# First attention: the negative maxima reach the score banks of four of nine key tiles by a ScalarE copy

## The chip, the cores and the metric

The kernel runs on one core of a Trainium2 chip. A core has TensorE (PE in the rows; PEld is its weight load), VectorE (DVE), ScalarE (ACT), GpSimd (POOL), and SyncE (SP), which here only issues DMA transfers. They run side by side and meet through semaphores. SBUF is the on-chip memory of 128 partitions; PSUM holds the banks into which TensorE accumulates. The metric is the device time of one execution in microseconds; lower is better.

## The reference, cut to what matters

Two transformer layers over x (2 batches of 1024 tokens, width 256) and a context of 77 tokens. The change touches only the first attention. Its queries are the 1024 tokens of x, its keys are the same 1024 tokens and the 77 of the context, with 16 heads of 64:

```python
def _L0_xattn_ref(x, latents, mask, g1, b1, g2, b2, Wq, Wkv, Wout):
    xn = layer_norm(x, g1, b1)
    ln_lat = layer_norm(latents, g2, b2)
    q = ln_lat @ Wq
    kv = jnp.concatenate([xn, ln_lat], axis=1) @ Wkv
    k, v = jnp.split(kv, 2, axis=-1)
    ...
    weight = jnp.einsum('bhld,bhnd->bhln', q * scale, k * scale)
    weight = jnp.where(full_mask[:, None, None, :], weight, neg)
    weight = jax.nn.softmax(weight.astype(jnp.float32), axis=-1).astype(q.dtype)
    out = jnp.einsum('bhln,bhnd->bhld', weight, v)
    out = out.transpose(0, 2, 1, 3).reshape(b, l, heads * dim_head)
    return out @ Wout
...
x = x + _L0_xattn_ref(ctx_1024, _layernorm(x, axis=-1), ...)
x = x + _L0_ffn_ref(_layernorm(x, axis=-1), ...)
x = x + _L1_xattn_ref(_layernorm(x, axis=-1), ctx_1024, ctx_1024, ...)
x = x + _L1_ffn_ref(_layernorm(x, axis=-1), ...)
```

The softmax subtracts each query's largest score before the exponential, and that subtraction is what the change does in another way.

## The kernel before, in words

The whole of `attention_phase` is cut into units. A unit is one pair of heads and 512 queries (`TB`) of one batch. There are 8 pairs of heads and 4 units in each (`UNITS`; j = 0, 1 for batch 0, j = 2, 3 for batch 1), 32 units in all, in a hardware loop over the pairs with the four units written out.

In a unit the keys go by in nine tiles t = 0 to 8, eight of 128 keys and one of 77. Scores are kept transposed, keys on the partitions and queries along them, so that the probabilities feed the next product as they are. For one tile TensorE computes the scores of both heads into one of two double banks `att_sc` (`scores`, L834). Values are split in a high and a low part, and so a tile takes three products for each head (high by high, high by low, low by high). A fourth product, of `att_onesr` (all ones) with `att_qm`, adds the negative maximum of each query: row 0 and row 64 of `att_qm` hold the 512 negative maxima of the one and the other head, its other rows are zero. The instructions for the two heads use different rows of the array; the rows of the trace show such a pair as x2. ScalarE then writes the exponentials from `att_sc` to one of six buffers `att_probs` (L655; L657 for the last tile, with the mask as bias). TensorE multiplies them with `att_v` into `att_po` (`values`, L846), and GpSimd adds the tiles up in `att_acc` for the sum of the softmax (L602, L607). Tile t + 2 uses the bank of tile t: TensorE may write it when the exponentials of t are done (`pe.wait_ge(exp_done, g + 1)`, L876).

Side jobs are woven into this. They belong to the next unit or the last one, and use three banks `att_side` in turn. `max` and `cmax` are the products from which VectorE takes the next unit's maxima (L711, L714); `k` and `q` project the next keys and queries, which ScalarE copies (L631) and VectorE splits (L747); `turn` transposes the negative maxima to a row (L811, L725); `sum`, `inv` and `out` finish the unit before. After `turn` SyncE moves the row into `att_qm` with two small transfers (L553), and the next unit's scores begin with a wait for them (`pe.wait_ge(row_in, ...)`, L914).

Nothing but `unit_order` (L444) sets the order. The same list is walked by every engine, each taking its own jobs from it. It has three stretches:

- s0 to s4 with ten `max` jobs between them (and a `k` job where j is even), then `sum` and values 0 to 3;
- `inv`, s5, two `max`, s6, two `max`, a `k` job where j is even, s7, two `max`, values 4 to 6;
- the two `cmax`, s8, `turn`, `out` and `q` jobs, values 7 and 8.

The queue of values is reloaded by SyncE at the end of units 1 and 3 of a pair (`load_values`, L544).

Of the kernel before, what the change touches and what calls it, by code (L numbers as in the profile page):

```python
# [6 lines left out]
ACT = mybir.ActivationFunctionType  # L7
# [11 lines left out]
P = 128  # L19
# [7 lines left out]
TB = 512  # L27
# [30 lines left out]
def f32(ap):  # L58

    return ap.bitcast(F32)  # L60
# [81 lines left out]
H0, DH = 16, 64  # L142
INNER = H0 * DH
NKT = S // P + 1
# [286 lines left out]
UNITS = 4  # L431
# [5 lines left out]

SIDE = ("max", "cmax", "q", "k", "turn", "sum", "inv", "out")  # L440
PAIRED = ("max", "cmax", "out")

# [12 lines left out]
def attention_phase(nc, wraw, wrest, par_in, wout, mask, mask_cols, yh, yl, ctx_h, ctx_l, v_dram, x, ident):  # L455
    orders = [unit_order(j) for j in range(UNITS)]
    plan = [[job for job in order if job[0] in SIDE] for order in orders]
    flat = [job for unit in plan for job in unit]
    JOBS = len(flat)
# [4 lines left out]
    PRO = len(prologue)  # L464
# [6 lines left out]
    PRO_SPLITS = sum(kind in "qk" for kind, _ in prologue)  # L471

    pro_splits = [n for n, (kind, _) in enumerate(prologue) if kind in "qk"]

    def user_before(n):
# [4 lines left out]
    with ExitStack() as stack:  # L480
        al = Alloc(nc, stack, "att")
# [7 lines left out]
        qh, ql, qm = ([al.sb(f"{n}{s}", [P, TB], F32R) for s in range(2)] for n in ("qh", "ql", "qm"))  # L489
# [8 lines left out]
        o_sum = al.sb("o_sum", [P, 2 * P])  # L498
        ones = al.sb("ones", [P, QUARTER])
        onesr = al.sb("onesr", [P, P], F32R)  # L500
        mx = al.sb("mx", [P, 8, 3])
        negmax = al.sb("negmax", [P, 8])
        maxrow = al.sb("maxrow", [8, P], F32R)
# [5 lines left out]
        sc = [al.ps(f"sc{i}", [P, 2, TB]) for i in range(2)]  # L509
# [14 lines left out]
        high_done = al.sem("high_done")  # L524
        negmax_done = al.sem("negmax_done")
        row_in = al.sem("row_in")
        sc_ready = al.sem("sc_ready")
        exp_done = al.sem("exp_done")
        pv_done = al.sem("pv_done")
# [9 lines left out]
        @block.sync  # L539
        def _(sp):  # L540
            sp.dma_start(keep_u[:, :, :], mask.unsqueeze(0).to_broadcast([P, B, C])).then_inc(mask_in, 16)
            sp.dma_start(mcol_u[0:C, :], mask_cols).then_inc(mask_in, 16)

            def load_values(b, pair):  # L544
                rows = v_dram[b * (NKT - 1):(b + 1) * (NKT - 1), :, ds(pair * P, P)]
                sp.dma_start(v[b][:, 0:NKT - 1, :], rows.rearrange("t p n -> p t n")).then_inc(v_in[b], 16)
                sp.dma_start(v[b][0:C, NKT - 1, :], v_dram[NT + b, 0:C, ds(pair * P, P)]).then_inc(v_in[b], 16)

            def row_of_maxima(n, slot):

                sp.wait_ge(side_done, n + 1)
                for h in range(2):
                    sp.dma_start(f32(qm[slot][h * DH:h * DH + 1, :]).rearrange("o (t p) -> o t p", p=P),  # L553
                                 f32(maxrow[4 * h:4 * h + 4, :])).then_inc(row_in, 16)

            load_values(0, 0)
            load_values(1, 0)
            sp.dma_start(wo[:, :, :], wout.rearrange("(n p) d -> p n d", p=P)).then_inc(wo_in, 16)
            sp.wait_ge(qm_zero, 2)
            row_of_maxima(PRO - 2, 0)  # L560

            def pair(p, last):
                n = 0
                for j in range(UNITS):
                    for kind, i in plan[j]:
                        if kind == "turn":
                            row_of_maxima(p * JOBS + (PRO + n), (j + 1) % 2)
                        n += 1
                    if j % 2 and not last:

                        sp.wait_ge(pv_done, (p * UNITS + j + 1) * NKT + PSLOTS)
                        load_values(j // 2, p + 1)

            with sp.Fori(0, PAIRS - 1) as p:
                pair(p, False)
            pair(PAIRS - 1, True)
            sp.wait_ge(row_in, (PAIRS * UNITS + 1) * 32)

# [31 lines left out]
        @block.scalar  # L610
        def _(act):

            act.sem_inc(exp_done, 2)
            act.sem_inc(o_copied, 1)
            act.wait_ge(par_in, 16 * 4)

            def weights(p):


                for dst, src in ((wh, wraw), (wl, f32(wrest[:, :, :, :]))):  # L620
                    for s in range(2):
                        last = nc.scalar.activation(dst[:, :, s, :], src[:, :, s, ds(p * P, P)], ACT.Copy,  # L622
                                                    scale=0.125 if s == 0 else 1.0)
                last.then_inc(wh_done, 1)

            def high(kind, i, n, bank, kslot):

                act.wait_ge(side_ready, n + 1)
                w = CP if (kind, i) == ("k", 2) else TB
                dst = qh[i % 2][:, :] if kind == "q" else kh[kslot][:, i * TB:i * TB + w]  # L630
                nc.scalar.activation(dst, side[bank][:, 0:w], ACT.Copy).then_inc(high_done, 1)  # L631

            weights(0)
            for n in pro_splits:
                high(*prologue[n], n, n % SIDE_BANKS, 0)
            act.wait_ge(init_pool, 1)
            act.wait_ge(wo_in, 16)
            act.wait_ge(init_dve, 2)

            with act.Fori(0, PAIRS) as p:  # L640
                for j in range(UNITS):
                    u = p * UNITS + j
                    n = first_job[j]

                    def exponentials(t):
                        g = u * NKT + t
                        rows = P if t < NKT - 1 else C
                        act.wait_ge(sc_ready, g + 1)

                        act.wait_ge(pv_done, g + 1)  # L650
                        act.wait_ge(acc_done, g + 1)
                        src = sc[(j * NKT + t) % 2][0:rows, :, :]
                        dst = probs[(j * NKT + t) % PSLOTS][0:rows, :, :]
                        if t < NKT - 1:
                            nc.scalar.activation(dst, src, ACT.Exp).then_inc(exp_done, 1)  # L655
                        else:
                            nc.scalar.activation(dst, src, ACT.Exp, bias=mcol[0:C, j // 2:j // 2 + 1]).then_inc(exp_done, 1)  # L657

                    for kind, i in orders[j]:
                        if kind == "s":  # L660
                            exponentials(i)
                            if j == 1 and i == 1:

                                act.wait_ge(side_ready, p * JOBS + (PRO + last_out[0] + 1))
                                nc.scalar.activation(wop[:, :].unsqueeze(1), wo[:, ds(p, 1), :], ACT.Copy).then_inc(wop_done, 1)
                            if j == 2 and i == 1:
                                act.wait_ge(side_done, p * JOBS + (PRO + first_job[2]))
                                weights(p + 1)
                        elif kind in "qk":
                            high(kind, i, p * JOBS + (PRO + n), n % SIDE_BANKS, (j // 2 + 1) % 2)  # L670
                        n += kind in SIDE

                    act.wait_ge(pv_done, u * NKT + (NKT + PSLOTS))

                    act.wait_ge(side_ready, p * JOBS + (PRO + last_out[j] + 1))
                    nc.scalar.activation(o_raw[:, :], po[:, :], ACT.Copy).then_inc(o_copied, 1)

        @block.vector
        def _(dve):
# [74 lines left out]
            with dve.Fori(0, PAIRS) as p:  # L754
                n = h = 0
                for j in range(UNITS):
                    u = p * UNITS + j
                    was = (j - 1) % UNITS
                    for kind, i in orders[j]:
                        if kind not in SIDE:  # L760
                            continue
# [15 lines left out]
        def _(pe):  # L777
# [56 lines left out]
            def scores(j, t):  # L834
                rows = P if t < NKT - 1 else CP - 1
                dst = sc[(j * NKT + t) % 2]
                k_h, k_l, q_h, q_l, q_m = kh[j // 2], kl[j // 2], qh[j % 2], ql[j % 2], qm[j % 2]
                keys = slice(t * P, t * P + rows)
                terms = ((k_h, keys, q_h), (k_h, keys, q_l), (k_l, keys, q_h), (onesr, slice(0, rows), q_m))
                for m, (kk, cols, qq) in enumerate(terms):  # L840
                    for h in range(2):
                        last = pe.matmul(dst[0:rows, h, :], kk[rows_of[h], cols], qq[rows_of[h], :],  # L842
                                         start=(m == 0), stop=(m == 3))
                last.then_inc(sc_ready, 1)

            def values(j, t):  # L846
# [21 lines left out]
            with pe.Fori(0, PAIRS) as p:  # L868
                n = 0
                for j in range(UNITS):  # L870
                    u = p * UNITS + j

                    def scores_of(t):
                        g = u * NKT + t

                        pe.wait_ge(exp_done, g + 1)  # L876
                        scores(j, t)


# [1461 lines left out]
```

## Time and profile before

| | before |
|---|---|
| median of 3 runs | 1567.43 us |
| lowest, highest | 1566.54, 1572.8 us |
| the profiled execution | 1561.22 us |
| its span, first to last instruction | 1559.4 us |
| TensorE busy | 1329.7 us (85%) |
| VectorE busy | 976.3 us (63%) |
| GpSimd busy | 709.2 us (45%) |
| ScalarE busy | 677.7 us (43%) |

A row of a group shows line, engine, operation, what is written and read with its shape, the count, then the busy time in us and the mean of one in ns, then the idle time of the engine ahead of it and what ended that. Matmuls are pipelined: they overlap, so that the distance from one start to the next is what one costs, and not its duration. Rows of a timeline begin with the start in us and the duration in us.

### The profile page before, as it was taken

The page shows a single profiled execution, that of the slowest core. Times are in us where ns is not written, and L with a number is a line of the kernel's source. Part 1 is how long each engine was busy: PE and PEld are TensorE (multiplying, and loading weights), DVE is VectorE, ACT ScalarE, POOL GpSimd, SP SyncE. Part 2 cuts the span into 40 slices and gives each one's busy share as a digit, 9 for nine tenths or more (in the row PEclk, how much of TensorE's full clock was granted, in tenths as well). Part 3 has the DMA queues.
Part 4 walks back from the last instruction along what each step waited for, and adds up shares of the span by engine and source line. Part 5 has one row for each costly group of instructions (what it writes and reads, how often), then busy time and mean ns, then how long its engine had stood idle before and what let it go on. Part 6 is the DMA issues. An engine that isn't in the chain of part 4 may idle for free. (4 is left out here: it accounts for less than half of the span.)

```text
span 1559.4 us, 24540 instructions
## 1 busy us (share of the span) xinstructions
PE 1329.7 (85%) x8338; PEld 822.5 (53%) x8349; DVE 976.3 (63%) x1750; ACT 677.7 (43%) x898; POOL 709.2 (45%) x323
## 2 busy tenths in 40 slices
PE   5969999999999999999999999979997676689008
PEld 4645555555555555555555555547665454468008
DVE  5265565566656656556556556573886789466884
ACT  5224343444443443444434334335554533347653
POOL 3316667577576675676676666632001322100100
PEclk9969999999999999999999999989998988799559
DMA  5420000000000000000000000032002000000001
GB/s 201 178 57 1 16 15 0 15 15 0 15 15 0 15 15 14 1 15 15 0 15 15 0 17 1 1 107 75 1 1 94 1 1 1 1 0 0 0 0 55
DMA packets 38122, 38.49 MB, mean 25 GB/s; under 512 B 2606, under 2 KB 34714, under 8 KB 38068
## 3 DMA queue, kind: packets, MB, share of 16 engines
q1 hardware_dynamic: 38068, 37.75, 7.4%
q8 instruction: 36, 0.59, 0.2%
q14 instruction: 18, 0.15, 0.0%
HBM read 26.49 MB, written 11.12 MB: 24 GB/s over the span
## 5 line engine op out<-in xcount | busy, mean ns | idle before, releaser
L607 POOL TENSOR_TENSOR att_acc<-att_acc,att_probs 128x1024 f32<-128x1024 f32 (+1 forms) x224 | 531.3, 2372 | 85.9 <-ACT att_probs L655 45.7
L711 DVE TENSOR_REDUCE att_mx<-att_side 128x1 f32<-128x512 f32 x528 | 338.9, 686 | 88.0 <-PE att_side L801 86.9
L655 ACT ACTIVATE att_probs<-att_sc 128x1024 f32<-128x1024 f32 x256 | 261.8, 1025 | 227.7 <-PE att_sc L842 218.8
L850 PE MATMUL att_po<-att_probs,att_v 128*64 128x512 f32 (+1 forms) x1152 | 268.4, 601 | 0.0
L602 POOL TENSOR_TENSOR att_acc<-att_probs 128x1024 f32<-128x1024 f32 x32 | 76.6, 2392 | 244.6 <-ACT att_probs L655 244.6
L850 PEld LDWEIGHTS att_po<-att_probs,att_v 128*64 128x64 f32 (+1 forms) x1152 | 74.2, 136 | 143.1 <-issue 133.3
L737 DVE SCALAR_TENSOR_TENSOR res_x<-att_side,att_o_inv,res_x 128x256 f32<-128x256 f32 x264 | 115.6, 479 | 35.5 <-PE att_side L830 25.2
L842 PE MATMUL att_sc<-att_qh,att_kh 64*128 64x512 f32 (+1 forms) x576 | 126.6, 434 | 7.3 <-ACT att_probs L655 2.8
L801 PE MATMUL att_side<-att_kh,att_qh 64*128 64x512 f32 x528 | 123.1, 462 | 6.6 <-DVE att_mx L711 5.4
L842 PE MATMUL att_sc<-att_qh,att_kl 64*128 64x512 f32 (+1 forms) x576 | 115.9, 397 | 0.0
L842 PE MATMUL att_sc<-att_qm,att_onesr 64*128 64x512 f32 (+1 forms) x576 | 115.2, 393 | 0.0
L842 PE MATMUL att_sc<-att_ql,att_kh 64*128 64x512 f32 (+1 forms) x576 | 114.8, 393 | 0.0
L2246 PE MATMUL ffn_pm<-ffn_wt_h,res_yh 128*128 128x256 f32 x96 | 28.1, 293 | 74.1 <-DVE res_yl L2193 74.1
L657 ACT ACTIVATE att_probs<-att_sc,att_mcol 77x1024 f32<-77x1024 f32 x32 | 35.5, 1109 | 112.9 <-PE att_sc L842 112.9
L830 PE MATMUL att_side<-att_wop,att_o_raw 64*128 64x256 f32 x528 | 80.0, 397 | 5.1 <-DVE res_x L737 3.7
L842 PEld LDWEIGHTS att_sc<-att_qh,att_kh 64*128 64x128 f32 (+1 forms) x576 | 53.6, 181 | 55.5 <-issue 47.2
L801 PEld LDWEIGHTS att_side<-att_kh,att_qh 64*128 64x128 f32 x528 | 50.5, 187 | 58.3 <-DVE att_mx L711 52.3
L1983 POOL PARTITION_ALL_REDUCE ffn_scale<-ffn_peak x5 | 2.2, 435 | 159.3 <-DVE ffn_peak L2113 127.9
L797 PE MATMUL att_side<-res_yh,att_wh 128*128 128x512 f32 x136 | 62.2, 457 | 14.5 <-ACT att_wl L622 8.4
L1549 POOL TENSOR_TENSOR nar_pr<-nar_pr,nar_tot 128x1232 f32<-128x1232 f32 x16 | 36.0, 2247 | 83.6 <-DVE nar_tot L1710 83.6
L1147 ACT ACTIVATE moe_hidden<-moe_pup 128x512 bf16<-128x512 f32 (+1 forms) x96 | 50.0, 594 | 46.9 <-PE moe_pup L1384 46.9
L731 DVE RECIPROCAL att_o_inv<-att_side 128x8 f32<-128x8 f32 x33 | 6.8, 207 | 101.3 <-PE att_side L824 101.3
(313 smaller groups left out, 2427.9 us busy)
## 6 DMA issues: line engine op xcount, KB each, us to landing
v_scratch<-val_vs SPq DMA_DIRECT2D x16, 512.0 KB
att_v<-v_scratch SPq DMA_DIRECT2D x16, 512.0 KB
moe_raw<-w_upT SPq DMA_DIRECT2D x2, 1408.0 KB
res_x<-x SPq DMA_DIRECT2D x4, 512.0 KB, 6.8
moe_raw<-w_downT SPq DMA_DIRECT2D x2, 1024.0 KB, 6.5
out<-res_x SPq DMA_DIRECT2D x4, 512.0 KB, 2.9
att_qm<-att_maxrow SPq DMA_DIRECT2D x66, 2.0 KB
wv_raw<-L_xattn_Wkv SPq DMA_DIRECT2D x1, 1024.0 KB
```

The costliest lines, as they stand in the source:

```text
L602: nc.gpsimd.tensor_tensor(a[:, :, :], probs[(j * NKT) % PSLOTS][:, :, :], slot[:, :, :], ALU.add).then_inc(acc_done, 2)
L607: nc.gpsimd.tensor_tensor(a[0:rows, :, :], a[0:rows, :, :], slot[0:rows, :, :], ALU.add).then_inc(acc_done, 1)
L655: nc.scalar.activation(dst, src, ACT.Exp).then_inc(exp_done, 1)
L711: nc.vector.tensor_reduce(mx[:, 4 * head + tile, half:half + 1], bank[:, :], AX.X, ALU.max).then_inc(side_done, 1)
L737: last = nc.vector.scalar_tensor_tensor(out=x[:, tile + at, :], in0=bank[:, at * D:(at + 1) * D], scalar=o_inv[:, 4 * head + local + at:4 ...
L797: last = pe.matmul(bank[:, 0:w], wt[:, k, s, :], rhs, start=(m == 0), stop=(m == 5))
L801: last = pe.matmul(bank[:, :], qh[unit % 2][rows, tile * P:(tile + 1) * P], kh[kslot][rows, half * TB:(half + 1) * TB], start=True, stop=True)
L830: last = pe.matmul(bank[:, tile * D:(tile + 1) * D], o_raw[rows, local * P:(local + 1) * P], wop[rows, :], start=(tile == 0), stop=True, s ...
L842: last = pe.matmul(dst[0:rows, h, :], kk[rows_of[h], cols], qq[rows_of[h], :], start=(m == 0), stop=(m == 3))
L850: last = pe.matmul(po[rows_of[h], :], v[j // 2][0:rows, t, rows_of[h]], pr[0:rows, h, :], start=(t == 0), stop=(t == NKT - 1), skip_group_ ...
L1147: nc.scalar.activation(hidden[n % 2][0:HR[i], i, :], pup[i][0:HR[i], :], ACT.Relu).then_inc(relu_done, 1)
L1549: nc.gpsimd.tensor_tensor(p, p, tot[n % 2][:, :].unsqueeze(2).to_broadcast([P, H1, C]), ALU.mult).then_inc(norm_done, 1)
```

## The change

For tiles 5 to 8 (`LAID` = 5) the fourth product is left out. SyncE, after the row of maxima is in `att_qm`, lays it out over all 128 partitions in a new tensor `att_mlaid` (128 x 2 x 512), with one transfer for each head, whose source is one row of `att_qm` read 128 times. ScalarE, after the exponentials of tile t, copies `att_mlaid` into the same double bank for tile t + 2, and TensorE's three products accumulate on that. TensorE waits for the copy (`laid`) where it waited for the exponentials.

```diff
+LAID = 5
...
+        mlaid = al.sb("mlaid", [P, 2, TB])
...
-            def row_of_maxima(n, slot):
+            def row_of_maxima(n, slot, units, last):
 
                 sp.wait_ge(side_done, n + 1)
                 for h in range(2):
                     sp.dma_start(f32(qm[slot][h * DH:h * DH + 1, :]).rearrange("o (t p) -> o t p", p=P),
                                  f32(maxrow[4 * h:4 * h + 4, :])).then_inc(row_in, 16)
+                if last:
+                    return
+                sp.wait_ge(row_in, units * 32)
+                for h in range(2):
+                    sp.dma_start(mlaid[:, h, :], f32(qm[slot][h * DH:h * DH + 1, :]).unsqueeze(1).to_broadcast([1, P, TB])
+                                 ).then_inc(mlaid_in, 16)
...
                             nc.scalar.activation(dst, src, ACT.Exp, bias=mcol[0:C, j // 2:j // 2 + 1]).then_inc(exp_done, 1)
+                        if LAID <= t + 2 < NKT:
+
+                            if t + 2 == LAID:
+                                act.wait_ge(mlaid_in, u * 32 + 32)
+                            act.wait_ge(exp_done, g + 1 + 2)
+                            nc.scalar.activation(sc[(j * NKT + t) % 2][:, :, :], mlaid[:, :, :], ACT.Copy).then_inc(laid, 1)
...
-                terms = ((k_h, keys, q_h), (k_h, keys, q_l), (k_l, keys, q_h), (onesr, slice(0, rows), q_m))
+                terms = [(k_h, keys, q_h), (k_h, keys, q_l), (k_l, keys, q_h)]
+                if t < LAID:
+                    terms.append((onesr, slice(0, rows), q_m))
                 for m, (kk, cols, qq) in enumerate(terms):
                     for h in range(2):
                         last = pe.matmul(dst[0:rows, h, :], kk[rows_of[h], cols], qq[rows_of[h], :],
-                                         start=(m == 0), stop=(m == 3))
+                                         start=(m == 0 and t < LAID), stop=(m == len(terms) - 1),
+                                         skip_group_check=(t >= LAID))
...
-                        pe.wait_ge(exp_done, g + 1)
+                        if t < LAID:
+                            pe.wait_ge(exp_done, g + 1)
+                        else:
+                            pe.wait_ge(laid, u * (NKT - LAID) + (t - LAID + 1))
                         scores(j, t)
```

SyncE, from the row of maxima that unit 1 of a pair makes to the loads of the values, before (L553 is the row, L546 and L547 the values, ISA a wait):

```order
L551 REGISTER_ALU
L553 DMA att_qm<-att_maxrow 1x4x128 x2
L571 ISA
L546 ISA
L546 DMA att_v<-v_scratch 128x8x128
```

and now (L558 is the row, L566 the two new transfers, L551 the values):

```order
L556 REGISTER_ALU
L558 DMA att_qm<-att_maxrow 1x4x128 x2
L564 ISA
L566 DMA att_mlaid<-att_qm 128x1x512 x2
L585 ISA
L551 ISA
L551 DMA att_v<-v_scratch 128x8x128
```

Between the row and the values there are now a wait for the row's arrival and two transfers that write 128 x 512 numbers each.

ScalarE in unit 1, exponentials 3 to 7, before (L655 an exponential, the register row ahead of it sets up its wait):

```order
L648 REGISTER_ALU
L655 ACTIVATE att_probs<-att_sc 128x1024
L648 REGISTER_ALU
L655 ACTIVATE att_probs<-att_sc 128x1024
L648 REGISTER_ALU
L655 ACTIVATE att_probs<-att_sc 128x1024
L648 REGISTER_ALU
L655 ACTIVATE att_probs<-att_sc 128x1024
L648 REGISTER_ALU
L655 ACTIVATE att_probs<-att_sc 128x1024
```

and now (L670 an exponential, L676 the wait for `att_mlaid`, L678 a copy into the bank), from exponential 3 to exponential 6:

```order
L670 ACTIVATE att_probs<-att_sc 128x1024
L676 ISA
L677 REGISTER_ALU
L678 ACTIVATE att_sc<-att_mlaid 128x1024
L663 REGISTER_ALU
L670 ACTIVATE att_probs<-att_sc 128x1024
L677 REGISTER_ALU
L678 ACTIVATE att_sc<-att_mlaid 128x1024
L670 ACTIVATE att_probs<-att_sc 128x1024
L677 REGISTER_ALU
L678 ACTIVATE att_sc<-att_mlaid 128x1024
L670 ACTIVATE att_probs<-att_sc 128x1024
```

A copy now stands between any two exponentials from 3 to 7, and the first of these copies stands behind the wait for the new transfers, with exponential 4 queued behind it.

## Rows read from the trace of the kernel before

**Rows 1.** The page: busy us (share of the span) and instructions.

```profile
PE 1329.7 (85%) x8338; PEld 822.5 (53%) x8349; DVE 976.3 (63%) x1750; ACT 677.7 (43%) x898; POOL 709.2 (45%) x323
```

**Rows 2.** A stretch: length; busy PE, PEld, DVE, ACT, POOL; clock, DMA share, GB/s.

```profile
500.00:600.00 100.00, 96.65 (x609) 53.72 (x610) 60.96 (x117) 43.09 (x52) 62.98 (x27) 1.00 0.04 11
```

**Rows 3.** The page, costliest groups: the fourth product.

```profile
L842 PE MATMUL att_sc<-att_qm,att_onesr 64*128 64x512 f32 (+1 forms) x576 | 115.2, 393 | 0.0
```

**Rows 4.** Groups by line, shapes apart: ScalarE's copy of half a double bank.

```profile
L676 ACT ACTIVATE att_o_raw<-att_po 128x512 f32<-128x512 f32 x32 | 19.1, 598 | 83.7 <-PE att_po L850 83.7
```

**Rows 5.** Timeline, unit j = 3, TensorE from tile 5 to tile 7.

```profile
548.73 0.50 PE L842 MATMUL att_sc<-att_qh,att_kh 64*128 64x512 f32 x2
...
549.29 0.40 PE L842 MATMUL att_sc<-att_qh,att_kl 64*128 64x512 f32 x2
549.53 0.39 PE L842 MATMUL att_sc<-att_qm,att_onesr 64*128 64x512 f32 x2
...
549.99 0.39 PE L842 MATMUL att_sc<-att_qh,att_kh 64*128 64x512 f32 x2
...
551.27 0.40 PE L842 MATMUL att_sc<-att_qh,att_kh 64*128 64x512 f32 x2
```

**Rows 6.** Timeline, unit j = 2 before it, TensorE, starts of tiles 5, 6 and 7.

```profile
520.31 0.51 PE L842 MATMUL att_sc<-att_qh,att_kh 64*128 64x512 f32 x2
...
521.57 0.39 PE L842 MATMUL att_sc<-att_qh,att_kh 64*128 64x512 f32 x2
...
524.70 0.50 PE L842 MATMUL att_sc<-att_qh,att_kh 64*128 64x512 f32 x2
```

**Rows 7.** Timeline, ScalarE: two exponentials back to back; exponential 3 of unit j = 3.

```profile
507.87 2.19 ACT L655 ACTIVATE att_probs<-att_sc 128x1024 f32<-128x1024 f32 x2 [0.44 <-PE att_sc L842]
...
542.43 1.03 ACT L655 ACTIVATE att_probs<-att_sc 128x1024 f32<-128x1024 f32 x1 [0.25 <-PE att_sc L842]
```

**Rows 8.** Timeline, SyncE: the rows of maxima, and a load of the values.

```profile
500.91 1.21 SPq L553 DMA_DIRECT2D att_qm<-att_maxrow  x2
506.91 0.39 SPq L546 DMA_DIRECT2D att_v<-v_scratch  x1
...
531.31 1.24 SPq L553 DMA_DIRECT2D att_qm<-att_maxrow  x2
...
557.90 1.21 SPq L553 DMA_DIRECT2D att_qm<-att_maxrow  x2
```

**Rows 9.** Stretches, same columns as rows 2: DMA rates, the last two columns.

```profile
12.00:14.00 2.00, 0.23 (x2) 0.00 (x0) 1.68 (x8) 0.65 (x2) 0.00 (x0) 1.00 1.00 399
507.50:508.00 0.50, 0.50 (x8) 0.41 (x6) 0.00 (x0) 0.14 (x1) 0.00 (x0) 1.00 0.02 5
508.00:509.00 1.00, 1.00 (x12) 0.62 (x10) 0.91 (x2) 0.89 (x1) 0.00 (x0) 1.00 0.78 179
533.00:533.50 0.50, 0.50 (x2) 0.43 (x3) 0.50 (x2) 0.17 (x1) 0.50 (x1) 1.00 0.02 4
533.50:537.00 3.50, 3.50 (x21) 1.76 (x19) 2.08 (x5) 0.60 (x1) 0.57 (x1) 1.00 0.00 0
```

**Rows 10.** Waits: who waited for whom, us in total, times, longest us.

```profile
PE att_side L811 <- DVE att_negmax L719: 7.8, 33, 1.3
```

**Rows 11.** Stretches: the clock around an idle time, and in busy work.

```profile
109.00:110.00 1.00, 1.00 (x8) 0.88 (x6) 0.78 (x2) 1.00 (x1) 0.00 (x0) 0.63 0.00 0
110.00:111.00 1.00, 1.00 (x8) 0.80 (x7) 0.50 (x1) 0.26 (x2) 0.00 (x0) 0.50 0.00 0
113.00:114.00 1.00, 1.00 (x6) 0.86 (x5) 0.91 (x2) 0.90 (x1) 1.00 (x1) 1.00 0.00 0
1032.00:1034.00 2.00, 0.00 (x0) 0.00 (x0) 1.93 (x10) 1.25 (x1) 0.32 (x1) 0.50 0.66 135
1042.00:1044.00 2.00, 2.00 (x7) 1.17 (x5) 1.56 (x9) 1.02 (x3) 0.00 (x0) 0.50 1.01 379
```

**Rows 12.** Timeline, TensorE: the idle time that ended at 1035.38 us.

```profile
1035.38 1.97 PE L1293 MATMUL moe_pw<-res_ident,moe_y 128*128 128x128 f32 x8 [7.99 <-DVE moe_y L1175]
```

More of the change, by code:

```diff
@@ L526, in attention_phase @@
         row_in = al.sem("row_in")
+        mlaid_in = al.sem("mlaid_in")
+        laid = al.sem("laid")
         sc_ready = al.sem("sc_ready")
@@ L559, in _ @@
             sp.wait_ge(qm_zero, 2)
-            row_of_maxima(PRO - 2, 0)
+            row_of_maxima(PRO - 2, 0, 1, False)
             def pair(p, last):
@@ L566, in pair @@
                         if kind == "turn":
-                            row_of_maxima(p * JOBS + (PRO + n), (j + 1) % 2)
+                            row_of_maxima(p * JOBS + (PRO + n), (j + 1) % 2, p * UNITS + (j + 2),
+                                          last and j == UNITS - 1)
                         n += 1
@@ L614, in _ @@
             act.sem_inc(o_copied, 1)
+            LAYERS = NKT - LAID
             act.wait_ge(par_in, 16 * 4)
```

## The prediction

> **What bounds the kernel now.** The busy times come first: TensorE is busy for 1329.7 of 1559.4 us, more than any other engine [rows 1]. A share over the whole span hides its stages, so the next view is a stretch inside the first attention: of 100 us TensorE is busy for 96.65 at a granted clock of 1.00, VectorE for 60.96, GpSimd for 62.98, ScalarE for 43.09, and the DMA share is 0.04 [rows 2]. The attention is TensorE's, whatever leaves it should shorten the kernel, and ScalarE has room. Then the timeline shows what one product costs: in tile 5 of unit j = 3 the third product starts at 549.29, the fourth at 549.53, and the next tile at 549.99 with one `max` product between [rows 5]. A pair of products is one step of 0.23 us, though each lasts 0.39; the group's 393 ns counts the overlap [rows 3]. Two units follow each other in 57.0 us: from the row of maxima at 500.91 over 531.31 to 557.90 it is 30.40 and 26.59 us [rows 8]. The longer one belongs to an even unit, with three `k` jobs.
>
> **What is removed.** Four pairs in 32 units, 128 x 0.23 = 29.4 us of TensorE if nothing else ended a stretch. The pair of tile 8 gives nothing to the end of the unit: behind it stands `turn`, which waits for VectorE's negative maxima already, 33 times and 7.8 us in all [rows 10]. What s8 loses becomes more of that wait. Three pairs are left, 0.69 us in each unit, 22 us in all.
>
> **What ScalarE gets.** Four copies of 128 x 1024 in each unit. No row shows ScalarE writing a score bank. Upper bound: an exponential of the same size, two of which took 2.19 us back to back, 1.09 us for each with its start [rows 7]. Lower bound: 0.60 us, as for half as many numbers [rows 4]. I take 1.09, the row of the same size. 128 x 1.09 = 140 us more busy time, some 4.4 us in a unit of 28.5 that has 12.3 now: no new bound by itself. It is a longer way round a bank, though: tile t + 2 now waits for the exponentials of t and a copy, which ScalarE does in one line: exponential 4, copy 6, exponential 5, copy 7.
>
> **The new transfer.** All four copies need `att_mlaid`, and copy 5 stands ahead of exponential 4. Count from the moment R at which SyncE issues the row of maxima for a unit: 500.91 for unit j = 2, 531.31 for j = 3 [rows 8]. Bytes of the second move until 533.5, 2.2 us after its R, and none in the 3.5 us after that [rows 9]. A transfer's own bytes start some 1.1 us after its issue: the values were issued at 506.91, moved at 5 GB/s up to 508.0 and at 179 then [rows 8, 9]. With 0.1 for the wait between (estimate), the first bytes of `att_mlaid` move at R + 3.4.
>
> They are 2 x 128 x 2048 = 524,288 bytes, written to 128 partitions but read from one partition each half. No row shows such a source. One end: the source doesn't matter, and it goes as fast as the fastest stretch, 399 GB/s with all 16 DMA engines busy [rows 9]: 1.3 us. Other end: reads of one partition come one after the other, and the 16 engines together get no more than one of them gets when all are fed, 399 / 16 = 24.9 GB/s: 21.0 us. The nearest row is the row of maxima itself, which touches one partition at its far end and shows 4 GB/s in its half microsecond, though it is too small for a rate [rows 9]. I take 24.9 GB/s. `att_mlaid` is then in place at R + 24.4.
>
> The Trainium skill (SBUF — State Buffer, Door 1: The DMA port swizzle) has a rule that speaks against this change: transfer rate goes by how many of 16 ports the partitions reach, and four partitions behind one port gave 27.6 GB/s. By it the two halves, one partition each, would take 19.0 us rather than 21.0, and the sum below would be 64 us less, some 1777. No run here shows it yet.
>
> **Where it is waited for.** In the odd unit j = 3 tile 5 started at 548.73, R + 17.4 [rows 5, 8]; in the even unit j = 2, which has a `k` job ahead of it, at 520.31, R + 19.4 [rows 6, 8]. Now copy 5 can end no sooner than 24.4 + 1.1 = R + 25.5: 8.1 and 6.1 us late. Exponential 4 and copy 6 follow on ScalarE to 27.7, exponential 5 and copy 7 to 29.9.
> - Odd unit: s6 would follow s5 by 1.26 - 0.23 and so start at 26.5; it waits until 27.7. s7 would start at 28.7 and waits until 29.9. From s7 to the next R it was 557.90 - 551.27 = 6.63; less 0.23 it is 6.4 [rows 5, 8]. New length 36.3, before 26.6: + 9.7.
> - Even unit: s6 at 27.7. s7 comes 3.13 us after it, with a `k` job between, less 0.23: 30.6, later than copy 7. Then 531.31 - 524.70 = 6.61, less 0.23 [rows 6, 8]: 37.0, before 30.4: + 6.6.
>
> Together + 16.3 us for two units, 16 times: + 261 us. Who waits meanwhile: GpSimd for exponential 4 and VectorE for the `max` jobs, both with idle time to lose [rows 2]. The values' loads stand behind the new wait on SyncE, but are issued 6 us after R [rows 8], when the row (2.2 us) has landed; their bytes queue behind those of `att_mlaid`, and are first used a unit later.
>
> **The clock.** TensorE now idles for some 6 to 8 us in each unit. Before, an idle time of 7.99 us ended at 1035.38 [rows 12]; the clock had fallen to 0.50, the level of 1.2 GHz, by 1032, and was still there at 1042 to 1044 [rows 11]. In busy work it was low from 109 to 113 us or so [rows 11]. Some 4 us at half speed cost 2 us of work; but after s5 TensorE waits for ScalarE by 2.3 us in odd units and 1.2 in even ones, which hides that much. I take 0.4 us for each unit, 13 us; bounds 0 and 2 us a unit, 0 to 64 us.
>
> **Sum.** 1561.2 us (the profiled execution, 1559.4 of it span) + 261 + 13 = 1835. The median of the runs is 6.2 us above that execution, so the forecast is **1841 us**. Range of this case alone: 1770 (a rate a tenth higher is 1.9 us a unit, 61 us; and no clock loss) to 1900 (clock loss in full, 51 us more).
>
> **Rivals.**
> 1. *The transfer is in time, and the copies eat what the products leave.* It decides at copy 5: s5 of an odd unit isn't late if `att_mlaid` is there by R + 16.3, which is 12.9 us for 512 KB, 41 GB/s, 1.6 times what I take. For it: 399 GB/s have been seen, and no row shows that a single source slows it. Then even units gain 0.69 us. In odd ones the third product of tile 5 ends at 549.7 [rows 5], exponential 5 starts there and copy 7 ends 2.18 us later, at 551.9. s7 started at 551.27 before: 0.63 late, less 0.23 for its own pair, 0.4 lost. Two units gain 0.3, in all 5 us: **1563 us**, no change that can be told.
> 2. *In time, and copies are cheap.* If a copy into the bank takes 0.60 [rows 4], copy 7 ends by 551.4 and odd units gain 0.1 too: 16 x 0.8 = 13 us, **1555 us**. With no wait at all it would be the full 22 us, 1545.
> 3. *Partly late.* The two halves have different source partitions; if both are read at once, at 50 GB/s, 10.5 us would do and this is rival 1. Anything between, say 33 GB/s and 16 us, ends copy 5 at R + 20.5: s5 is 3.1 and 1.1 us late, and the waits ahead of s6 and s7 less the products saved add 2.35 - 0.69 and 1.2 - 0.69. 16 x 6.4 = 102 us: **1670 us**.
>
> **Chances.** The forecast 0.52, the first rival 0.20, the second 0.14, the third 0.14. A measurement of this kernel tells 0.5% (7.8 us) from no change. Faster by more: 0.14. Within: 0.20. Slower: 0.66. The cases lie far apart, so the range that holds 8 in 10 has to reach from the second rival to the forecast's own range: **1550 to 1900 us**; 1770 to 1900 is the likeliest case's own.
>
> **What would show it.** In the profile after: a wait of ScalarE for the DMA of `att_mlaid` ahead of copy 5, and TensorE idle ahead of s5 for ScalarE, 6 to 8 us each time; a DMA share that stays high for some 20 us of each unit with a low rate in GB/s; rows of maxima 37 and 36 us apart; the clock below 1.00 in the attention. Wrong would be: bytes of `att_mlaid` gone within 13 us of their start, units of 28 us, and a copy's mean far from 1.0 us. If the DMA is early and TensorE still waits ahead of s7 in odd units, the first rival holds.

## The result, and the profile after

The changed kernel takes 1758.22 us (median of 4 runs, 1754.3 to 1764.0) against 1566.99 us (4 runs): a ratio of 1.1236, 95% interval 1.1203 to 1.1268. It is 12% slower, 191 us.

| | before | after |
|---|---|---|
| span of the profiled execution, us | 1559.4 | 1758.3 |
| two units, row of maxima to row of maxima, us | 57.0 | 69.56 |
| TensorE busy, us | 1329.7 | 1383.3 |
| ScalarE busy, us | 677.7 | 799.9 |

The page of after, busy time and two of its costliest groups (columns as in rows 1 and 3; idle time of the engine ahead of the group and what ended it stand last):

```profile
PE 1383.3 (79%) x8082; PEld 845.6 (48%) x8093; DVE 976.3 (56%) x1750; ACT 799.9 (45%) x1026; POOL 707.7 (40%) x323
...
L865 PE MATMUL att_sc<-att_qh,att_kh 64*128 64x512 f32 (+1 forms) x576 | 153.4, 528 | 148.6 <-ACT att_sc L678 143.4
...
L678 ACT ACTIVATE att_sc<-att_mlaid 128x1024 f32<-128x1024 f32 x128 | 131.6, 1028 | 276.4 <-DMA att_mlaid<-att_qm 273.4
```

TensorE has 256 products fewer than in [rows 1] and is busy 54 us longer: the ones that run at the lower clock, shown below, are slower. ScalarE's copy takes 1.03 us, the size of an exponential. Ahead of its copies ScalarE idled 273 us for the DMA of `att_mlaid`, and TensorE 143 us for the copies. The waits of after count how often (who waited for whom, us in total, times, longest):

```profile
ACT att_sc L678 <- DMA att_mlaid<-att_qm: 273.4, 32, 10.5
...
PE att_sc L865 <- ACT att_sc L678: 143.4, 37, 6.3
```

32 is once in each unit: the first copy, of tile 5, as it says in the code. SyncE's timeline gives the units and the transfers (compare [rows 8]):

```profile
487.69 1.36 SPq L558 DMA_DIRECT2D att_qm<-att_maxrow  x2
490.11 1.19 SPq L566 DMA_DIRECT2D att_mlaid<-att_qm  x2
521.52 1.33 SPq L558 DMA_DIRECT2D att_qm<-att_maxrow  x2
523.92 1.18 SPq L566 DMA_DIRECT2D att_mlaid<-att_qm  x2
527.45 4.49 SPq L551 DMA_DIRECT2D att_v<-v_scratch  x1
532.12 8.42 SPq L552 DMA_DIRECT2D att_v<-v_scratch  x1
...
557.25 1.36 SPq L558 DMA_DIRECT2D att_qm<-att_maxrow  x2
```

The odd unit is 33.83 us, the even one 35.73. Over all passes two units take 68.4 to 70.7 us, 69.2 in the mean, where before they took 56.8 to 57.0. Stretches of the odd one (columns as in rows 2, the granted clock third from last, then DMA share and GB/s):

```profile
492.00:500.00 8.00, 8.00 (x60) 4.75 (x58) 6.77 (x13) 4.70 (x5) 2.49 (x2) 1.00 0.91 28
500.00:501.00 1.00, 0.82 (x12) 0.27 (x10) 1.00 (x2) 0.00 (x0) 1.00 (x1) 1.00 0.90 74
501.00:508.00 7.00, 4.18 (x25) 1.26 (x18) 1.27 (x4) 0.00 (x0) 3.62 (x2) 1.00 0.73 26
508.00:510.00 2.00, 0.00 (x0) 0.00 (x0) 0.00 (x0) 0.86 (x1) 0.00 (x0) 0.88 0.06 7
510.00:512.00 2.00, 1.78 (x8) 1.17 (x8) 0.00 (x0) 1.97 (x3) 0.74 (x1) 0.50 0.00 0
```

For 17 us the DMA engines are busy to 0.7 or 0.9 and move some 28 GB/s but for one short peak, where 399 were seen [rows 9]. When the bytes are in, the clock is about to fall to 0.50. The timeline of TensorE and ScalarE in the same unit (start, duration, idle time before in brackets) shows what comes of it:

```profile
504.75 0.44 PE L845 MATMUL att_side<-res_ident,att_o_sum 128*128 128x128 f32 x2
...
509.13 1.03 ACT L678 ACTIVATE att_sc<-att_mlaid 128x1024 f32<-128x1024 f32 x1 [9.28 <-DMA att_mlaid<-att_qm]
510.10 1.01 ACT L670 ACTIVATE att_probs<-att_sc 128x1024 f32<-128x1024 f32 x1
510.21 0.80 PE L865 MATMUL att_sc<-att_qh,att_kh 64*128 64x512 f32 x2 [5.03 <-ACT att_sc L678]
...
511.13 1.03 ACT L678 ACTIVATE att_sc<-att_mlaid 128x1024 f32<-128x1024 f32 x1
...
512.22 0.80 PE L865 MATMUL att_sc<-att_qh,att_kh 64*128 64x512 f32 x2
...
514.22 0.80 PE L865 MATMUL att_sc<-att_qh,att_kh 64*128 64x512 f32 x2
```

Copy 5 starts 21.4 us after the row was issued at 487.69, tile 5 at 22.5 where it was 17.4 before, and tiles 6 and 7 follow each 2.0 us, one exponential and one copy later. A first product lasts 0.80 us there, in place of 0.50 [rows 5]: the clock.

### The profile page after: what moved, and what is told of

It reads as the page before. It is cut to its first block and busy times, and to the rows that moved or that the text cites. A ratio compares the mean times of both kernels' runs of the same rounds, so it can differ in the third digit from the quotient of the medians.

```text
span 1758.3 us, 24408 instructions
## 1 busy us (share of the span) xinstructions
PE 1383.3 (79%) x8082; PEld 845.6 (48%) x8093; DVE 976.3 (56%) x1750; ACT 799.9 (45%) x1026; POOL 707.7 (40%) x323
## 5 line engine op out<-in xcount | busy, mean ns | idle before, releaser
L670 ACT ACTIVATE att_probs<-att_sc 128x1024 f32<-128x1024 f32 x256 | 259.6, 1017 | 40.1 <-PE att_sc L865 36.7
L865 PE MATMUL att_sc<-att_qh,att_kh 64*128 64x512 f32 (+1 forms) x576 | 153.4, 528 | 148.6 <-ACT att_sc L678 143.4
L678 ACT ACTIVATE att_sc<-att_mlaid 128x1024 f32<-128x1024 f32 x128 | 131.6, 1028 | 276.4 <-DMA att_mlaid<-att_qm 273.4
L865 PEld LDWEIGHTS att_sc<-att_qh,att_kh 64*128 64x128 f32 (+1 forms) x576 | 61.1, 207 | 229.1 <-ACT att_sc L678 183.2
L822 PE MATMUL att_side<-att_kh,att_qh 64*128 64x512 f32 x528 | 132.3, 497 | 6.6 <-DVE att_mx L732 5.4
L758 DVE SCALAR_TENSOR_TENSOR res_x<-att_side,att_o_inv,res_x 128x256 f32<-128x256 f32 x264 | 115.6, 479 | 35.9 <-PE att_side L851 25.6
L865 PE MATMUL att_sc<-att_ql,att_kh 64*128 64x512 f32 (+1 forms) x576 | 130.1, 447 | 0.0
L865 PE MATMUL att_sc<-att_qh,att_kl 64*128 64x512 f32 (+1 forms) x576 | 130.1, 446 | 0.0
L822 PEld LDWEIGHTS att_side<-att_kh,att_qh 64*128 64x128 f32 x528 | 59.5, 222 | 50.8 <-DVE att_mx L732 39.4
L818 PE MATMUL att_side<-res_yh,att_wh 128*128 128x512 f32 x136 | 68.9, 506 | 13.0 <-ACT att_wl L637 8.4
L865 PEld LDWEIGHTS att_sc<-att_qh,att_kl 64*128 64x128 f32 (+1 forms) x576 | 63.3, 215 | 17.2
## 6 DMA issues: line engine op xcount, KB each, us to landing
att_mlaid<-att_qm SPq DMA_DIRECT2D x64, 256.0 KB, 14.8
```

The costliest lines, as they stand in the source:

```text
L678: nc.scalar.activation(sc[(j * NKT + t) % 2][:, :, :], mlaid[:, :, :], ACT.Copy).then_inc(laid, 1)
L758: last = nc.vector.scalar_tensor_tensor(out=x[:, tile + at, :], in0=bank[:, at * D:(at + 1) * D], scalar=o_inv[:, 4 * head + local + at:4 ...
L818: last = pe.matmul(bank[:, 0:w], wt[:, k, s, :], rhs, start=(m == 0), stop=(m == 5))
L822: last = pe.matmul(bank[:, :], qh[unit % 2][rows, tile * P:(tile + 1) * P], kh[kslot][rows, half * TB:(half + 1) * TB], start=True, stop=True)
```

## The experiments

Each kernel was timed beside the kernel before on the same chip. There were three chips, on which the kernel before took 1561.5 us (experiments 1 and 2, all four tiles in 3, the first kernel of 4), 1564.9 us (5, the first two kernels of 6, the first of 7) and 1566.6 us (the others), so across experiments the ratios are compared.

**1. Another source for the same bytes.** After with

```diff
-                    sp.dma_start(mlaid[:, h, :], f32(qm[slot][h * DH:h * DH + 1, :]).unsqueeze(1).to_broadcast([1, P, TB])
+                    sp.dma_start(mlaid[:, h, :], wo[:, 2 * h:2 * h + 2, :].rearrange("p a d -> p (a d)")
...
+            sp.wait_ge(wo_in, 16)
```

> The two transfers into att_mlaid read 128 partitions of the output weights in place of one row of maxima; bytes, shape and target stay, so the values laid out are not the maxima. Theory (the single source partition is the limit): the bytes move at over 200 GB/s and are there some 8 us after the row was issued, ScalarE no longer waits for a DMA ahead of copy 5, and the time falls from 1758 to about 1563 us, within 0.5% of before. Rival 1 (on-chip transfers of this size are slow whatever they read): nothing changes, 1758. Rival 2 (the copies are what costs): the DMA wait goes but TensorE still waits ahead of tiles 5 to 7, over 1600 us.

Measured: 1559.27 us, ratio to before 0.9979 (0.9955 to 1.0003). The whole loss is gone. Its row of the page's DMA issues (size, median us from issue to landing):

```profile
att_mlaid<-att_wo SPq DMA_DIRECT2D x64, 256.0 KB, 2.4
```

and, of the same kernel, the stretch in which the bytes move (DMA share and GB/s last):

```profile
504.00:505.00 1.00, 1.00 (x6) 0.31 (x6) 0.90 (x3) 0.00 (x0) 0.00 (x0) 1.00 0.98 377
```

2.4 us in place of 14.8, 377 GB/s in place of 28, with the same number of bytes, the same shape, target, queue and waits in each unit (the line with `wo_in` stands once, ahead of the loop). So it is the source, one row of one partition for 128 targets, and not transfers inside the chip as such. The rival of costly copies falls too: all 128 copies are in this kernel. A row of one partition differs from 128 rows in two things, though: it lies in one place, and it is read again and again. The next experiment takes the second of them.

**2. The row by way of DRAM.** After, with the row also written to DRAM and laid out from there:

```diff
+                sp.dma_start(rows_dram[slot], f32(maxrow[:, :])).then_inc(stored_in, 16)
...
-                sp.wait_ge(row_in, units * 32)
+                sp.wait_ge(stored_in, units * 16)
                 for h in range(2):
-                    sp.dma_start(mlaid[:, h, :], f32(qm[slot][h * DH:h * DH + 1, :]).unsqueeze(1).to_broadcast([1, P, TB])
+                    sp.dma_start(mlaid[:, h, :], rows_dram[slot, 4 * h:4 * h + 4, :].rearrange("t p -> (t p)").unsqueeze(0).to_broadcast([P, TB])
```

> The row of maxima is also written to DRAM, and att_mlaid is laid out from there (one 2 KB row read 128 times for each head). Theory: DRAM has no single narrow source, so the layout is in place about 9 us after the row was issued, before copy 5 (R + 16.3 is what an odd unit allows), and the time is 1563 us (1558 to 1570). Rival (any row read 128 times is slow, on chip or not): 25 GB/s again and about 1770 us.

Measured: 1560.58 us, 0.9991 (0.9972 to 1.0010), no difference from before. Each half of the layout lands after 3.3 us though its row is read 128 times here too. So reading one row 128 times is not slow in itself. What is left is the way round by ScalarE. Its row of the DMA issues:

```profile
att_mlaid<-maxima_scratch SPq DMA_DIRECT2D x64, 256.0 KB, 3.3
```

and its waits for the copies (us in total, times, longest):

```profile
PE att_sc L869 <- ACT att_sc L681: 10.7, 16, 0.7
```

16 waits, one in each odd unit, 0.7 us each: tile 7 behind copy 7. Its odd units take 26.95 us (26.59 before), its even ones 29.92 (30.40). So 0.36 us is lost and 0.48 won. This is the first rival of the prediction, which had 0.4 lost and 0.69 won.

**3. The most there is to win.** The kernel before, with the product with ones left out for tiles 5 to 8, and then for tile 8 alone (`(8,)` in place of `(5, 6, 7, 8)`):

```diff
+                terms = terms[:3] if t in (5, 6, 7, 8) else terms
```

> The kernel before, with the product with ones left out for tiles 5 to 8 and nothing in its place (no maximum is subtracted there). It is the most that the change could ever bring. Theory: three of the four pairs count, the one of tile 8 runs into the wait for the negative maxima: 22 us, 1545 us. Rival: all four count, 29 us, 1538. Rival: TensorE isn't what bounds the stretch, less than 10 us.

> The kernel before with the product with ones left out for tile 8 alone (no maximum subtracted there). Theory: it stands ahead of the transpose that waits for VectorE's negative maxima anyway: no change, within 1.5 us of before, and that wait grows from 7.8 to about 15 us. Rival: it counts like any other, 7 us faster.

Measured: 1551.51 us, 0.9932 (0.9914 to 0.9949), some 10 us, for all four tiles; the ratio for tile 8 alone is 0.9981 (0.9958 to 1.0004), with spans of 1559.3 and 1559.4 us. Tile 8 is as predicted: its product runs into the wait for the negative maxima, which grows from 7.8 us [rows 10] by 7.4, and 32 pairs of 0.23 us are 7.4. The wait in the kernel without it:

```profile
PE att_side L811 <- DVE att_negmax L719: 15.2, 33, 1.3
```

Of tiles 5 to 7, though, half of the 22 us isn't there: the rival that something other than TensorE bounds the stretch is nearer than the theory. The timeline of TensorE in an odd unit without the products:

```profile
542.97 0.50 PE L843 MATMUL att_sc<-att_qh,att_kh 64*128 64x512 f32 x2
...
543.77 0.40 PE L801 MATMUL att_side<-att_kh,att_qh 64*128 64x512 f32 x2
544.00 0.40 PE L843 MATMUL att_sc<-att_qh,att_kh 64*128 64x512 f32 x2
...
544.47 0.40 PE L843 MATMUL att_sc<-att_qh,att_kl 64*128 64x512 f32 x2
544.95 0.50 PE L801 MATMUL att_side<-att_kh,att_qh 64*128 64x512 f32 x2
545.29 0.39 PE L843 MATMUL att_sc<-att_qh,att_kh 64*128 64x512 f32 x2
```

and VectorE's timeline of that kernel, then of the kernel before:

```profile
544.21 3.85 DVE L711 TENSOR_REDUCE att_mx<-att_side 128x1 f32<-128x512 f32 x6 [0.92 <-PE att_side L801]
```

```profile
550.19 3.85 DVE L711 TENSOR_REDUCE att_mx<-att_side 128x1 f32<-128x512 f32 x6 [1.14 <-PE att_side L801]
```

Six maxima take VectorE 3.85 us without a gap in both. TensorE's weight loads for the `max` products wait for them, before and then without the four products:

```profile
PEld att_side L801 <- DVE att_mx L711: 52.3, 159, 1.3
```

```profile
PEld att_side L801 <- DVE att_mx L711: 63.5, 160, 1.3
```

That is 11.2 us more, half of the 22. Tile 6 comes 1.03 us after tile 5, but its `max` products start 0.48 after its third product where a step is 0.23, and tile 7 comes 1.29 us after tile 6, as it did before (1.28). An odd unit wins 0.23 us, the first step. By SyncE's rows of maxima four units take 112.4 us (469.27 to 581.64), where four of before took 113.8 (474.35 to 588.13): 0.7 us less for two units, and not 1.4.

**4. Only the tiles that are free.** Experiment 2 with copies for tiles 5 and 6 alone, and then for tile 7 of even units too:

```diff
-                        if LAID <= t + 2 < NKT:
+                        if t + 2 in LAIN[j]:
...
+LAIN = [[5, 6], [5, 6], [5, 6], [5, 6]]
```

The second kernel has `[5, 6, 7]` for the two even units.

> As the run before, but only tiles 5 and 6 are laid by a copy, tiles 7 and 8 keep the product with ones. Theory (copies 5 and 6 lie under the values and cost nothing, copy 7 holds up tile 7 in odd units, copy 8 buys nothing): each unit gains two pairs, 0.46 us, 32 times 14.7 us: 1552 us, 0.9% faster than before. Rival (ScalarE's copies hide wholly): dram_row is faster than this one by up to 7 us. Rival (something else takes the gain): within 3 us of before.

> dram_row_tiles_5_6 with a copy for tile 7 too in even units, where a job of keys stands ahead of tile 7. Theory from drop_5_to_8 (VectorE's maxima set the pace from tile 5 to 7, so that only what shortens the way to the values behind them counts): even units gain up to 0.2 us more, 3 us, 1550 us. Rival: the copy delays ScalarE's copy of the keys and nothing is left, 1553 or more.

Measured: 0.9938 (0.9921 to 0.9955) for tiles 5 and 6, and 0.9905 (0.9876 to 0.9933) with tile 7 of the even units. The intervals don't part the two, and the medians, 1553.22 and 1553.06 us, are from two chips. The rows of maxima do: odd units take 26.3 to 26.4 us in both, and each even unit past the first pair is 0.2 us shorter with tile 7 (29.7 and 30.0 us in turn, against 30.0 and 30.2). That is the 0.2 us, 3 us in all, of the second expectation. Units of 26.3 and of 29.7 to 30.0 us are also what experiment 3 shows with all four products left out, so in the attention the second kernel gets all that leaving them out gives. These copies lie under the values 0 to 3, where ScalarE had nothing to do. The first expectation asked for 14.7 us. Two units of its kernel take 56.3 to 56.6 us, where before they took 56.8 to 57.0: some 7 us in all by the units, and 10 by the ratio, for the reason shown in experiment 3.

**5. The transfers alone.** The kernel before, with the two transfers added that nobody reads:

> The kernel before, with the same two transfers into att_mlaid in each unit, which nobody waits for or reads; all products with ones stay. It shows what 18 us of busy DMA engines in each unit cost the rest (the values' loads queue behind them). Theory: nothing, within 0.3% of before; the whole loss of the change is ScalarE's wait. Rival: the later values or the row of maxima hold TensorE up, 10 us and more.

Measured: 1.0014 (0.9972 to 1.0057), span 1559.1 us. The busy DMA engines by themselves cost nothing that could be told here (the interval reaches from 0.3% faster to 0.6% slower).

**6. What holds the source up.** After, with the second head's half issued by GpSimd:

```diff
+            def second_half(slot, units):
+                pool.wait_ge(row_in, units * 32)
+                nc.gpsimd.tensor_tensor(pad[:, :], ones[:, 0:1], ones[:, 0:1], ALU.add)
+                nc.gpsimd.dma_start(mlaid[:, 1, :], f32(qm[slot][DH:DH + 1, :]).unsqueeze(1).to_broadcast([1, P, TB])).then_inc(mlaid2_in, 16)
```

> The change, with the second head's half of the layout issued by GpSimd (its own queue) after its last sum of the unit, so that the two halves, whose sources are partitions 0 and 64, can be read at once. Theory A (what limits is the way out of one source partition, and the two partitions have separate ways): each half still moves at some 29 GB/s, both together at 55 to 60, the layout is in place at about R + 13, in time for copy 5, and the time is near before, 1560 to 1570 us. Theory B (one limit for all reads of this kind, wherever they come from): still 29 GB/s in all and 18 us, 1750 to 1770 us.

> As two_queues, but both halves read the same partition 0 (the second head is given the first one's maxima). Theory A: the shared source partition limits again, 29 GB/s for both together, 18 us, 1750 to 1770 us. Theory C (two queues are faster by themselves, the partition is no matter): like two_queues, 1560 to 1570.

> As two_queues, but the second head's half is read from partition 20 of the output weights (fixed data, not the maxima) instead of partition 64, the first still from partition 0. In two_queues both halves together moved at 28 to 29 GB/s. Theory A' (partitions 0 and 64 share one way out, 20 has another): both together at 55 or more, the layout in place by about R + 13, 1560 to 1570 us. Rival (reads of one row many times are served one at a time, whatever queue and partition): 28 to 29 GB/s again, about 1750 us.

Measured: 1.1192 (1.1131 to 1.1254) from partitions 0 and 64, 1.1533 (1.1470 to 1.1596) from partition 0 twice, 1.1156 (1.1085 to 1.1227) from partitions 0 and 20. The DMA issues of the first, by queue:

```profile
att_mlaid<-att_qm POOLq DMA_DIRECT2D x33, 256.0 KB, 18.6
att_mlaid<-att_qm SPq DMA_DIRECT2D x32, 256.0 KB, 11.2
```

(the addition of one column ahead of the issue takes GpSimd 0.2 us), and stretches of the same kernel while the bytes move (DMA share and GB/s last):

```profile
488.00:494.00 6.00, 6.00 (x46) 3.70 (x44) 4.88 (x10) 3.71 (x5) 1.39 (x1) 1.00 0.90 27
494.00:496.00 2.00, 1.82 (x19) 1.00 (x18) 2.00 (x4) 0.99 (x1) 1.92 (x2) 1.00 1.16 59
496.00:502.00 6.00, 4.34 (x26) 1.26 (x18) 1.43 (x4) 0.00 (x0) 3.78 (x2) 1.00 0.79 26
```

The same seam between the two halves, in the kernel that reads partition 0 twice:

```profile
512.00:514.00 2.00, 1.82 (x16) 0.65 (x16) 1.84 (x4) 0.00 (x0) 2.00 (x1) 1.00 1.25 36
```

Both expectations of a doubled rate (A of the first, A' of the third) failed, and the time came out about as theory B and the rival had it. The kernel that reads one partition twice was slower than either of its expectations, 1803 us. One half was moved after the other, though both had been issued within 0.4 us of each other: SyncE's landed at 11 us, GpSimd's at 19. Only where one ends and the other begins, with two source partitions, did the rate double, to 59 GB/s over 2 us; in the changed kernel the same spot shows 50 over 2 us. With one partition for both halves it shows 36. Both halves from one partition are slower than from two by 53 us, 1.7 us in each unit. That fits a limit at the source partition, with the engines serving one transfer before the next, but no run here had both at work for longer than 2 us. Nor does a run tell whether GpSimd's half waited for the engines or started late by itself, as GpSimd never issued it alone. From partition 20 a 6 us stretch around the seam reached 42 GB/s (38 in the first kernel), and the time hardly moved. What exactly is narrow stays open.

**7. The clock.** After, with useless products ahead of tile 5:

```diff
+                        if (kind, i) == ("s", 5):
+                            bank_free(n)
+                            for _ in range(WARM[j]):
+                                pe.matmul(side[n % SIDE_BANKS][:, :], onesr[:, :], yh[:, 0, 0:TB], start=True, stop=True)
```

> The change, with useless products in the idle time ahead of tile 5: 20 of 512 columns in odd units and 13 in even ones, into the side bank that the next job writes anyway. They fill the wait but don't shorten it; what they save is the clock. Theory: the granted clock stays at 1.00, and the side jobs behind tiles 5 to 7 go at full speed: in the change's own profile some 0.6 us in odd and 1.0 us in even units, 25 us in all, 1733 us. The prediction's term was 13 us, 1745. Rival (ScalarE's steps hide the slow clock wholly): no change, 1758.

> As kept_busy with 8 useless products in each unit, 32 in a pass of the loop, as many as the change took out, so that TensorE's program is no longer than before. kept_busy lost 49 to 51 us units once in each pass, with TensorE waiting for nothing but its own instructions, while instructions were fetched by DMA behind the layout's transfers; its other units were 2 us in 69.6 shorter. Theory: no fetches now, all units even; TensorE still idles 1.5 to 3 us ahead of tile 5, and if that keeps the clock at 1.00 the time is 1725 to 1740 us. Rival (the clock falls all the same): 1755 to 1762.

Measured: 1845.01 us, 1.1805 (1.1736 to 1.1874), and with 8 products 1812.78 us, 1.1603 (1.1518 to 1.1688): slower, not faster. The rows of maxima tell why. In the first, three units of each pass of the loop are 33 to 36 us, and one is about 50. TensorE's timeline in such a unit of the first:

```profile
560.61 0.80 PE L866 MATMUL att_sc<-att_qh,att_kh 64*128 64x512 f32 x2 [9.64 <-issue]
...
568.70 0.58 PE L866 MATMUL att_sc<-att_qm,att_onesr 64*128 64x512 f32 x1 [3.88 <-issue]
```

There are 14 such waits, two in each of seven passes, and none in the changed kernel:

```profile
PE att_sc L866 <- issue: 95.3, 14, 10.2
```

Nothing that the profile shows was awaited; the DMA queues of the page have 90 packets of kind instruction there, 27 in the changed kernel, so that I take it for TensorE's own program being fetched, behind 512 KB of slow layout. No run shows that directly. Eight products, no more than the change took out, still brought 63 packets and a unit of 48 to 50 us in every second pass. My count of what fits was wrong.

The undisturbed units still answer the question, though no median does. In the first kernel two of them, from 477.60 to 545.27, take 67.67 us where after has 69.56, and the granted clock there is 1.00:

```profile
480.00:520.00 40.00, 37.35 (x225) 21.01 (x224) 21.35 (x42) 18.95 (x25) 19.41 (x9) 1.00 0.52 32
```

Almost all of the 1.9 us is in the even unit: from tile 5 to the next row 11.1 us against 13.0. In the odd unit ScalarE's 2.0 us steps hide the slow clock. In the even one tile 7 waits for no copy: tile 6's products and `max` take 2.0 us in place of 1.1, and the `k` job behind them, which waits for nobody, 2.6 in place of 1.6. That is 0.95 us for each unit, 30 us in all, an estimate from one pair of units. Over all passes even units of the changed kernel take 35.9 us in the mean, and those of this one that stand ahead of the long unit 33.6 to 34.4, which would be 32 us; the odd units are too uneven (32.9 to 35.9) to add to it.

## Why the prediction was right, and where it wasn't

The direction, the mechanism and the place held: ScalarE waits once a unit for the layout ahead of copy 5, TensorE ahead of tile 5, and the time lay in the range, which was 350 us wide so as to hold the rivals too. It was 12 us under the lower end (1770) of the likeliest case's own range. The predicted time, 1841, was 83 us too high. By steps:

- *The transfer in place at R + 24.4.* It was R + 21.4. This term was mis-sized, and it is the main one: 3.0 us in 32 units are 96 us. I had divided the fastest rate seen by 16 engines and taken 24.9 GB/s; 28 were moved. No row chose between this end and the other, 399 GB/s; that the slow end was taken was a judgement, with 0.52 put on it, and its reason (the engines read one partition one after another) is not shown by any run, as experiment 6 leaves open what is narrow. The start of the bytes, R + 3.4, was right (the transfers were issued at R + 2.4, and the stretch from 491 on is busy).
- *The rule of the Trainium skill* (SBUF — State Buffer, Door 1: The DMA port swizzle), 27.6 GB/s for four partitions behind one port, agrees with the 28 GB/s of the trace: it gave 1777 us where the sum gave 1841, and the run gave 1758. By the same section partitions 0 and 64, or 0 and 20, are on different ports. Experiment 6 couldn't use that: two queues didn't make two transfers run side by side for more than 2 us.
- *From tile 5 to the next row.* Odd units: predicted 10.8 and 0.4 for the clock, measured 11.3. Even units: predicted 11.5 and 0.4, measured 13.0.
- *The clock,* 13 us taken: some 30 by the units of experiment 7. The place where nothing hid it, tile 6 and the `k` job of even units, was overlooked; the bounds, 0 and 64, held.
- *ScalarE's steps,* 1.09 us taken: 1.00. The copy is 1.03 us long and overlaps the next instruction.
- *What the products are worth.* Here a step failed rather than a size. "Three pairs are left, 0.69 us in each unit, 22 us in all": leaving out all four gives 10. VectorE's two maxima for each tile, 0.64 us each, take 1.28 us, and that is the distance from tile 6 to tile 7 in [rows 5]; four pairs of score products and one `max` pair are only 1.15. I read these rows as TensorE's pace. The 0.13 us between could have made me ask, but doesn't name VectorE by itself: tile 5, whose `max` product follows without a gap, also took 1.26, as its first step is 0.33. What hid VectorE was the average, 60.96 of 100 us [rows 2], from which the prediction says that it has idle time to lose; from tile 5 to tile 7 it has none.
- *Tile 8 buys nothing,* from [rows 10]: confirmed by itself.
- *The first rival* (in time, and copies eat the gain: 1563 us) is what experiments 1 and 2 give: 1559 and 1561.

The terms close: in the profiles two units are 12.6 us longer, 16 times 201 us, and the spans differ by 199. The sum had 17.1 for two units (with the clock): 2.9 too much in the odd unit and 1.7 in the even one, 16 times 4.6 is 73 of the 83 us, so that errors of both signs stand in it. The rest is mostly in the step from the profiled execution to the median: 6.2 us were added, and the median after lies 2 us under the profiled execution.

## What to carry to other kernels

Before a product is replaced by a layout, price the transfer by its narrower end, not by its bytes: one SBUF row read for all 128 partitions went at 28 GB/s, the same bytes from 128 partitions at 377, and by way of DRAM half a layout took 3.3 us, where it took 14.8 from one partition. Then compare its landing with the first instruction that needs it, which here stood in the middle of ScalarE's queue. And before work is taken off the busiest engine, look in the very stretch at what each other engine does in one of its steps: VectorE's two maxima filled 1.28 us of 1.28 there, though it was busy for 61% of the stretch around it.

## What the runs showed of the hardware that I had not expected

- SyncE's issue of a load was held while the DMA engines worked through the slow layout: 4.49 and 8.42 us for the two loads of the values, where they were 0.39 [rows 8] and 0.33 before, and 0.40 and 0.38 in experiment 1 with the fast source. It cost nothing that could be told: experiment 5 has it too (4.37 and 8.43).
- Adding products to the changed kernel's loop made it slower out of proportion: 66 in a pass cost 16 us or so once in each, with 90 instruction packets in the page for 27. It is likely that the packets came late because the DMA engines were busy, but no run has the added products without the slow layout.
- Two transfers on two queues, SyncE's and GpSimd's, issued within 0.4 us, moved one after the other at 26 to 28 GB/s each, and met only for some 2 us, at 59.
